# Raw z blocks copied out of PSUM ahead of the scan, their sigmoid made inside it on ScalarE and GpSimd

## The chip, the core and the metric

The kernel runs on one core of a Trainium2 chip. The metric is the device time of one execution in microseconds (us). PE is TensorE (matmuls), DVE is VectorE, ACT is ScalarE, POOL is GpSimd, SP is SyncE, which here only issues DMAs.

## The reference, cut to what matters

One layer: a Mamba-like mixer (a selective scan), and behind it a mixture of 32 experts with a shared expert. Only the mixer is touched. With 4 sequences of 256 tokens (1024 tokens), 512 inner channels and 16 states:

```python
xz = xn @ in_proj_w.T
x_inner, z = split(xz)
xc = silu(conv(x_inner) + conv_b)
x_ssm = xc @ x_proj_w.T
dt = softplus(x_ssm[..., -1:] * dt_w + dt_b)
A = -exp(A_log)
h = exp(dt * A) * h + (dt * xc) * B
y = sum_n(h * C) + D_param * xc
y = y * silu(z)
out = y @ out_proj_w.T + residual
```

`silu(z)` is z times sigmoid(z). It is needed only where y is complete.

## The kernel before

The 512 inner channels are 4 blocks `q` of 128 partitions; a tile of one block is 128x1024 (all tokens). The scan has 64 units `u = 16 q + n`, one per block and state. A unit takes:

- on ACT `decay(u)` (L1061): `exp(dt * A)` into PSUM, banks 0 and 1 for even units, 2 and 3 for odd ones. It waits until the scan two units earlier has ended;
- on POOL `dbu_unit(u)` (L1303): `dbu = dtu * B`, into one of four buffers; it waits for the scan four units earlier;
- on DVE `scan(u)` (L1497), one instruction with decay and `dbu` as inputs, writing `hs`;
- then the product with C and the sum over the states. Even units are "turned": PE transposes `hs` (`turn_h`, L641), ACT copies the eight pieces out scaled by C (`turned_times_c`, L1071, line 1078) into `hct`, PE turns them back and adds them to y (`y_add_turned`, L652). Odd units: PE broadcasts C (`c_bcast`, L618), DVE multiplies (`times_c`, L1511), PE adds (`y_add`, L634).

PSUM banks 6 and 7 (`pair(3)`) collect y during the scan. Each engine runs its own list, in the order in which the code issues it. DVE: scan(u), and behind an even scan(u) the times_c of u - 1; behind the second scan of a block `gate_y` (L1516), which multiplies the finished y of the block before by `sz`. ACT, for each even u: the eight copies of u, the softplus steps of a later block (table `softplus_at`, L130), decay(u + 3), decay(u + 4). POOL, for each block: 16 products `dbu`, and between them four instructions for the next block: `low_bits` ahead of product 8 (10 in block 0), `corrected` ahead of 10 (11), `make_dt` ahead of 11 (12), `make_dtu` ahead of 14. `low_bits` waits for the softplus step that ACT makes at the third unit (u = 6 in block 0, u = 16 q + 2 behind). PE, for each odd u: turn_h(u + 1), y_add(u), sometimes y_skip (the D term), c_bcast(u + 2), y_add_turned(u + 1).

Ahead of the scan ACT has the softplus of block 0 (L1010), then `silu_z` of blocks 1 to 3 (L1006), which reads the projection from PSUM and writes `sz`. Silu lies in another activation table than Exp and Ln, so a table is loaded ahead of the three silus (it shows at L1008) and another behind them (L1059). Block 0's silu is made earlier. The projection of z1 lies in banks 2 and 3, z2 in 6 and 7, z3 in 4 and 5, so the silus also free the banks. PE waits for z2 (`s_z` at 3) before `c_turned` (L611), which turns C into bank 7; behind it on PE stand six warm-up matmuls (`keep_warm(WARM_SCAN, ...)`, L665, recorded at line 536, two passes each), then a wait for z3 and `turn_h(0)`. DVE makes `dt` of block 0 (L1492), `dtu` (L1524), then a memset of the first columns of the decay banks (L1528), `dbu` 0 (L1531), and starts the scan.

The expert weights are 32 DMAs issued by SP (`load_expert`, L466): 13 behind the scan, the others later; PE and ACT wait for them at the expert tiles (two experts a tile) in groups of `GROUP_E = 4`.

Of the kernel before, what the change touches and what calls it, by code (L numbers as in the profile page):

```python
# [18 lines left out]
ALU = mybir.AluOpType  # L19
ACT = mybir.ActivationFunctionType  # L20
# [12 lines left out]
NH = TOK // HALF  # L33
# [3 lines left out]
NQ = DI // P  # L37
NS = 16
# [3 lines left out]
E, I, SI = 32, 176, 352  # L42
# [19 lines left out]
assert TILES % AHEAD == 0  # L62
ROW = D + 2 * E
EARLY_E, SECOND_E, THIRD_E, FREE_E = 13, 17, 24, 30
GROUP_E = 4
XG, YB, WBUF = 4, 4, 4
BIG = 1.5 * 2 ** 23
BOUNDED = "DVE takes the minimum with the last expert, and a sum of zeros and ones is not negative"
# [45 lines left out]
UNITS = NS * NQ  # L114


def turned(u):

    return u % 2 == 0 and u < UNITS - 2
# [29 lines left out]
def build(nc, x, w_in, params, w_out, e_bias, w_shared, w_exp, ident_d, sel_row_d, sel_c_d, sums_d, iotas_d, out):  # L149
    with ExitStack() as ctx:  # L150
# [3 lines left out]
        def sem(name):  # L154
            return ctx.enter_context(nc.semaphore(name))
# [131 lines left out]
        def pair(k):  # L287
            return ps[:, 2 * k:2 * k + 2, :].rearrange("p a b -> p (a b)")
# [32 lines left out]
        s_tap2 = sem("second_tap_ready")  # L321
        s_add = sem("second_tap_added")
        s_xc = sem("xc_halves_ready")
        s_z = sem("silu_z_ready")
        s_xp = [sem(f"x_proj_done{h}") for h in range(NH)]
        s_xs = [sem(f"xs_ready{h}") for h in range(NH)]
        s_dtb = sem("dt_row_broadcast")
# [65 lines left out]
        s_te = sem("tile_experts_ready")  # L393
        s_con = sem("index_constants_loaded")
        s_rows = sem("token_rows_stored")
        s_wx = [sem(f"experts_loaded{g}") for g in range(E // GROUP_E)]
        s_gat = [sem(f"rows_gathered{k}") for k in range(XG)]
        s_sca = [sem(f"tile_stored{k}") for k in range(YB)]
        s_sx = sem("tile_destinations_ready")
# [25 lines left out]
        def _(sp):  # L425
# [38 lines left out]
                sp.dma_start(wraw[:, b, 0:GU_COLS], w_shared[b][:, 0:GU_COLS]).then_inc(s_wld[b], 16)  # L464

            def load_expert(e):  # L466
                sp.dma_start(wexp[:, e * WE:(e + 1) * WE], w_exp[e]).then_inc(s_wx[e // GROUP_E], 16)

            for e in range(EARLY_E):
                load_expert(e)  # L470
# [61 lines left out]
        def _(pe):  # L532
# [334 lines left out]

            def tile_gate_up(j, at):

                if 2 * j < E and 2 * j % GROUP_E == 0:  # L870
                    pe.wait_ge(s_wx[2 * j // GROUP_E], 16 * GROUP_E)
                pe.wait_ge(s_xt, j + 1)
                pe.wait_ge(s_sec, j + 1)
                if j >= 2:
                    pe.wait_ge(s_ht, j - 1)
                for k in range(KD):
                    for h in range(2):
                        mm = nc.tensor.matmul(ps[h * HR:(h + 1) * HR, GUB[j % 2], 0:GU],  # L878
                                              xt[:, j % 2, k * P + h * HR:k * P + (h + 1) * HR],
                                              second[:, j % WBUF, k * GU:(k + 1) * GU] if h else  # L880
                                              wexp[:, bass.ds(at + k * GU, GU)], start=(k == 0), stop=(k == KD - 1),
                                              skip_group_check=True)
                mm.then_inc(s_gu, 1)
# [63 lines left out]
        def _(act):  # L947
# [58 lines left out]
            def silu_z(j):  # L1006
                act.wait_ge(s_inp, NH * (NQ + j + 1))
                nc.scalar.activation(sz[:, j, :], pair(IN_SLOT[NQ + j]), ACT.Silu).then_inc(s_z, 1)  # L1008
# [44 lines left out]
            nc.scalar.activation(a_sb[:], par[:, OFF_AL:OFF_AL + NQ * NS], ACT.Exp).then_inc(s_ea, 1)  # L1053
            act.wait_ge(s_dtb, NH)
            softplus(0)
            silu_z(1)
            silu_z(2)
            silu_z(3)
            nc.scalar.preload_act_table_set("natural_log_exp_and_others")  # L1059

            def decay(u):  # L1061
                q = u // NS
                if u % NS == 0:
                    act.wait_ge(s_dt, q + 1)
                if u >= 2:
                    act.wait_ge(s_scan, u - 1)
                dst = pair(u % 2).rearrange("p (b s) -> p b s", b=BATCH)[:, :, 1:SEQ]
                src = dt[:, q % 2, :].rearrange("p (b s) -> p b s", b=BATCH)[:, :, 1:SEQ]
                nc.scalar.activation(dst, src, ACT.Exp, scale=a_sb[:, u:u + 1]).then_inc(s_da, 1)  # L1069

            def turned_times_c(u):  # L1071
# [3 lines left out]
                for t in range(NT):  # L1075
# [5 lines left out]
                    if t % TPH == TPH - 1:  # L1081
                        ins.then_inc(s_ev, 1)

            act.wait_ge(s_zero, 1)
            act.wait_ge(s_a, 1)
            decay(0)
            decay(1)
            act.wait_ge(s_ctp, 1)
            nc.scalar.copy(token_c[:], ps[:, 7, 0:NT * NX].rearrange("p (t n) -> p t n", t=NT)[:, :, NS:2 * NS]).then_inc(s_tc, 1)
            decay(2)  # L1090
            act.wait_ge(s_tc, 1)
            for u in range(0, UNITS - 2, 2):
                turned_times_c(u)
                block_of, steps = softplus_at(u)
                if block_of < NQ:
                    softplus(block_of, steps)
                decay(u + 3)
                if u + 4 < UNITS:
                    decay(u + 4)
# [107 lines left out]

            def copy_weights(j, at):

                if 2 * j < E and 2 * j % GROUP_E == 0:  # L1210
                    act.wait_ge(s_wx[2 * j // GROUP_E], 16 * GROUP_E)
                if j >= WBUF:
                    act.wait_ge(s_dn, j - WBUF + 1)
                nc.scalar.copy(second[:, j % WBUF, :], wexp[:, bass.ds(at, WE)]).then_inc(s_sec, 1)  # L1214
# [48 lines left out]
        def _(pool):  # L1263
# [54 lines left out]
            def make_dt(q):  # L1318
# [3 lines left out]
                    pool.wait_ge(s_dtu, q - 1)  # L1322
                nc.gpsimd.tensor_tensor(dt[:, q % 2, :], sp_relu[:], sp_abs[:], ALU.add).then_inc(s_dt, 1)

            for q in range(NQ):
                pool.wait_ge(s_dtu, q + 1)
                for k in range(NS):
                    if q == 0:
                        pool.wait_ge(s_bbc[b_piece(k)], 16)
                    if q + 1 < NQ:  # L1330
                        if k == (8 if q else 10):
                            low_bits(q + 1)
                        if k == (10 if q else 11):
# [65 lines left out]
        def _(dve):  # L1399
# [115 lines left out]

            def gate_y(q):  # L1516
                dve.wait_ge(s_y, NS * (q + 1))
                nc.vector.tensor_tensor(sz[:, q, :], pair(3), sz[:, q, :], ALU.mult).then_inc(s_yz, 1)

            correction(0)  # L1520
            corrected(0)
            make_dt(0)
            dve.wait_ge(s_dt, 1)
            nc.vector.tensor_tensor(dtu[:, 0, :], dt[:, 0, :], xc[:, 0, :], ALU.mult).then_inc(s_dtu, 1)  # L1524
            dve.wait_ge(s_z, 2)
            dve.wait_ge(act_sp, 5)

            nc.vector.memset(ps[:, 0:4, :].rearrange("p a (b s) -> p (a b) s", s=SEQ)[:, :, 0:1], 0.0).then_inc(s_zero, 1)  # L1528
            dve.wait_ge(s_bbc[0], 16)
            dve.wait_ge(s_dtu, 1)  # L1530
            nc.vector.tensor_tensor(dbu[:, 0, :], dtu[:, 0, :], bbc[:, 0, :], ALU.mult).then_inc(s_dbu0, 1)  # L1531
# [396 lines left out]
```

## Time and profile before

| what | value |
|---|---|
| time, median of 3 runs | 578.64 us (578.37 to 581.6) |
| the profiled execution | 582.65 us, span 580.8 us, granted PE clock 0.982 |
| PE busy | 527.4 us (91%) |
| DVE busy | 441.5 us (76%) |
| ACT busy | 368.8 us (63%) |
| POOL busy | 369.5 us (64%) |
| first scan unit starts, last stretch of the scan ends | 49.3 us, 238.2 us |

The span runs from the first to the last instruction of the profiled execution. Busy shares are means over stages with different limits: projections and convolution to 49 us, the scan to 238 us, routing to 308 us, the 80 expert tiles to about 545 us, the sums behind them.

### The profile page before, as it was taken

How to read it: one execution, taken by the hardware profiler on the slowest of the kernel's cores; microseconds unless marked ns; L12 is line 12 of the kernel's file. 1: busy time of each engine (PE TensorE's matmuls, PEld its weight loads, DVE VectorE, ACT ScalarE, POOL GpSimd, SP SyncE). 2: the span in 40 equal slices, each digit the busy share in tenths (PEclk: the TensorE clock that was granted, in tenths of full speed). 3: DMA queues.
4: the chain of work that ended last, by engine and by line, in shares of the span. 5: the costliest groups of instructions: out<-in, count | busy, mean ns of one | idle time of the engine just before them, and what ended most of it. 6: DMA issues, size and time to landing. Idle time of an engine off the chain costs nothing.

```text
span 580.8 us, 10376 instructions
## 1 busy us (share of the span) xinstructions
PE 527.4 (91%) x3207; PEld 338.7 (58%) x3207; DVE 441.5 (76%) x889; ACT 368.8 (63%) x683; POOL 369.5 (64%) x273
## 2 busy tenths in 40 slices
PE   6998987899899899998997989999999999999982
PEld 6655564577577567576893445555555454555761
DVE  6888978999999999795973547776776666666375
ACT  3779976988888677336435656666666665666121
POOL 1937699999999996200013557776777667776243
PEclk9999998999999999997998989999999999999998
DMA  7039100000000000796374842332334533333293
GB/s 225 2 115 437 78 1 1 1 1 1 1 1 2 0 1 1 267 395 227 126 279 170 271 149 90 110 98 89 101 123 140 156 103 117 104 99 88 97 412 145
DMA packets 23150, 70.00 MB, mean 121 GB/s; under 512 B 5639, under 2 KB 9525, under 8 KB 22584
## 3 DMA queue, kind: packets, MB, share of 16 engines
q1 hardware_dynamic: 13224, 43.35, 20.7%
q0 software_dynamic: 7680, 21.51, 12.1%
q10 hardware_dynamic: 2192, 4.46, 2.0%
q8 instruction: 28, 0.46, 0.3%
q14 instruction: 26, 0.21, 0.1%
HBM read 56.85 MB, written 14.55 MB: 123 GB/s over the span
## 4 chain that ended last, share of the span: by engine, by line
PE 24%; POOL 21%; DVE 18%; issue 18%; DMA 9%; ACT 9%; DVEq 0%; POOLq 0%; SPq 0%; ACTq 0%
POOL dbu L1306 10%; DVE hs L1508 7%; PE ps L878 6%; PE ps L901 5%; DMA xg<-token_rows,gidx 4%; POOL xg L1359 4%; PE ps L735 3%; DMA expert_rows<-yb,sidx 3%; POOL expert_rows L1366 2%; DVE hs L1514 2%; ACT hct L1078 2%; DVE cacc L1453 2%; PE ps L936 2%; PE ps L891 2%; PE ps L785 2%
## 5 line engine op out<-in xcount | busy, mean ns | idle before, releaser
L1306 POOL TENSOR_TENSOR dbu<-dtu,bbc 128x1024 f32<-128x1024 f32 x63 | 147.5, 2369 | 15.8 <-DMA bbc<-b_scratch 12.9
L1508 DVE TENSOR_TENSOR_SCAN hs<-ps,dbu 128x1024 f32<-128x1024 f32 x64 | 143.7, 2276 | 11.7 <-issue 4.8
L1359 POOL DMA_INDIRECT xg<-token_rows,gidx x80 | 78.8, 985 | 91.3 <-DVE gidx L1751 60.0
L1214 ACT COPY second<-wexp 128x1216 f32 x80 | 96.5, 1206 | 59.1 <-PE ps L901 53.3
L1366 POOL DMA_INDIRECT expert_rows<-yb,sidx x80 | 81.2, 1015 | 51.3 <-issue 27.5
L878 PE MATMUL ps<-wexp,xt 128*64 x320 | 110.1, 466 | 1.8 <-ACT xt L1200 1.2
L878 PE MATMUL ps<-second,xt 128*64 128x352 f32 x320 | 110.2, 467 | 0.0
L901 PE MATMUL ps<-wexp,hT 88*64 x320 | 86.4, 393 | 0.0
L901 PE MATMUL ps<-second,hT 88*64 88x256 f32 x320 | 86.4, 393 | 0.0
L1078 ACT ACTIVATE hct<-ps,token_c 128x128 f32<-128x128 f32 x248 | 67.5, 385 | 21.3 <-PE ps L647 21.1
L1069 ACT ACTIVATE ps<-dt,a_sb 128x1020 f32<-128x1020 f32 x64 | 71.7, 1145 | 12.1 <-DVE hs L1508 12.0
L1796 DVE COPY hT<-ps 88x256 f32<-88x256 f32 x80 | 33.6, 420 | 52.8 <-PE ps L891 52.5
L1770 DVE SCALAR_TENSOR_TENSOR ht<-ps,xg,sgt 64x176 f32<-64x176 f32 x160 | 63.9, 399 | 11.3 <-ACT sgt L1206 7.5
L878 PEld LDWEIGHTS ps<-wexp,xt 128*64 128x64 f32 x320 | 43.7, 138 | 39.2 <-issue 27.3
L637 PE MATMUL ps<-hs,idn 128*128 128x512 f32 x128 | 61.8, 606 | 0.8 <-DVE hs L1514 0.8
L659 PEld LDWEIGHTS ps<-idn,hct 128*128 128x128 f32 x496 | 60.5, 192 | 2.8 <-issue 0.3
L659 PE MATMUL ps<-idn,hct 128*128 128x128 f32 x496 | 60.4, 275 | 0.0
L901 PEld LDWEIGHTS ps<-wexp,hT 88*64 88x64 f32 x320 | 37.4, 136 | 25.4 <-issue 13.9
L1200 ACT COPY xt<-ps 128x256 f32<-128x256 f32 x80 | 29.8, 373 | 29.3 <-PE ps L865 29.3
L878 PEld LDWEIGHTS ps<-second,xt 128*64 128x64 f32 x320 | 43.7, 138 | 0.0
L647 PE MATMUL ps<-idn,hs 128*128 128x128 f32 x248 | 32.9, 275 | 11.7 <-DVE hs L1514 10.8
L865 PE MATMUL ps<-idn,xg 128*128 128x128 f32 x160 | 31.7, 280 | 8.7 <-DMA xg<-token_rows,gidx 8.5
(216 smaller groups left out, 856.3 us busy)
## 6 DMA issues: line engine op xcount, KB each, us to landing
wexp<-w_exp SPq DMA_DIRECT2D x32, 608.0 KB, 9.0
bbc<-b_scratch SPq DMA_DIRECT2D x1, 4096.0 KB, 17.3
yall<-expert_rows SPq DMA_DIRECT2D x8, 512.0 KB, 12.0
yall<-expert_rows ACTq DMA_DIRECT2D x8, 512.0 KB, 12.7
bbc<-b_scratch SPq DMA_DIRECT2D x1, 2048.0 KB, 14.0
bbc<-b_scratch SPq DMA_DIRECT2D x1, 1536.0 KB, 8.2
shared_hidden<-sg SPq DMA_DIRECT2D x1, 1536.0 KB, 6.6
h_back<-shared_hidden SPq DMA_DIRECT2D x6, 256.0 KB, 2.7
```

What stands on the lines that cost most here:

```text
L637: mm = nc.tensor.matmul(ps[:, 6 + h, :], idn[:], hs[:, u % 4, h * HALF:(h + 1) * HALF], start=False, stop=(u % NS == NS - 1), skip_group_c ...
L659: mm = nc.tensor.matmul(ps[:, 6 + t // TPH, t % TPH * P:(t % TPH + 1) * P], hct[:, u // 2 % 2, t * P:(t + 1) * P], idn[:], start=(u % NS = ...
L878: mm = nc.tensor.matmul(ps[h * HR:(h + 1) * HR, GUB[j % 2], 0:GU], xt[:, j % 2, k * P + h * HR:k * P + (h + 1) * HR], second[:, j % WBUF, ...
L901: mm = nc.tensor.matmul(ps[h * HR:(h + 1) * HR, YBB[j % 2], 0:D], hT[0:HI, j % 2, k * P + h * HR:k * P + (h + 1) * HR], second[0:HI, j % W ...
L1069: nc.scalar.activation(dst, src, ACT.Exp, scale=a_sb[:, u:u + 1]).then_inc(s_da, 1)
L1078: ins = nc.scalar.activation(hct[:, u // 2 % 2, t * P:(t + 1) * P], ps[:, 4 + t // TPH, t % TPH * P:(t % TPH + 1) * P], ACT.Copy, scale=to ...
L1214: nc.scalar.copy(second[:, j % WBUF, :], wexp[:, bass.ds(at, WE)]).then_inc(s_sec, 1)
L1306: nc.gpsimd.tensor_tensor(dbu[:, u % 4, :], dtu[:, u // NS % 2, :], bbc[:, u % NS, :], ALU.mult).then_inc(s_dbu, 1)
L1359: nc.gpsimd.indirect_dma_start(xg[:, j % XG, :], None, rows_d, bass.IndirectOffsetOnAxis(gidx[:, j:j + 1], 0)).then_inc(s_gat[j % XG], 16)
L1366: nc.gpsimd.indirect_dma_start(y_d, bass.IndirectOffsetOnAxis(sidx[:, j % YB:j % YB + 1], 0), yb[:, j % YB, :], None, bounds_check=YROWS - ...
L1508: nc.vector.tensor_tensor_scan(hs[:, u % 4, :], pair(u % 2), dbu[:, u % 4, :], 0.0, ALU.mult, ALU.add).then_inc(s_scan, 1)
L1770: last = nc.vector.scalar_tensor_tensor(out=ht[rows, j % 2, :], in0=ps[rows, GUB[j % 2], I:GU], scalar=xg[rows, j % XG, bass.ds(e + D, 1)] ...
```

## The change

Blocks 1 to 3 of z are copied from PSUM to `sz` as they are (`raw_z`), with the first decay ahead of the second copy and the second decay ahead of the third. Their sigmoid is made during the scan, in each of blocks 1 to 3, at units 4, 6 and 8 (`sigmoid_at`), between the copies and the decays of that unit: `exp(-z)`, then `ln(1 + that)`, then `exp(-that)`, all in the table of exponentials and logarithms, kept in block 0's `xc`, which is free by then. POOL multiplies `sz` by it ahead of the product of unit 13 of the block. `gate_y` and `gate_last` wait for that product. On DVE the memset moves ahead of `dtu`. POOL waits for `dbu` 0, which DVE makes, before its first product. The expert loads are waited for in groups of 8, 8, 4, 4, 4, 4.

```diff
--- before.py
+++ after.py
@@ -62,7 +62,7 @@
 assert TILES % AHEAD == 0
 ROW = D + 2 * E
 EARLY_E, SECOND_E, THIRD_E, FREE_E = 13, 17, 24, 30
-GROUP_E = 4
+LOADS = (range(8), range(8, 16)) + tuple(range(e, e + 4) for e in range(16, E, 4))
 XG, YB, WBUF = 4, 4, 4
 BIG = 1.5 * 2 ** 23
 BOUNDED = "DVE takes the minimum with the last expert, and a sum of zeros and ones is not negative"
@@ -114,6 +114,10 @@
 UNITS = NS * NQ
 
 
+def load_of(e):
+    return next(g for g, es in enumerate(LOADS) if e in es)
+
+
 def turned(u):
 
     return u % 2 == 0 and u < UNITS - 2
@@ -135,6 +139,12 @@
     if q == 0:
         return 1, {0: (0,), 2: (1, 2), 4: (3, 4), 6: (5,), 8: ()}[k]
     return q + 1, {0: (4,), 2: (5,), 4: (), 6: (), 8: ()}[k]
+
+
+def sigmoid_at(u):
+
+    q, k = divmod(u, NS)
+    return q, {4: 0, 6: 1, 8: 2}.get(k) if q else None
 
 
 def softplus_steps(q):
@@ -321,7 +331,9 @@
         s_tap2 = sem("second_tap_ready")
         s_add = sem("second_tap_added")
         s_xc = sem("xc_halves_ready")
-        s_z = sem("silu_z_ready")
+        s_z = sem("z_evicted")
+        s_sig = sem("sigmoid_step")
+        s_sz = sem("silu_z_ready")
         s_xp = [sem(f"x_proj_done{h}") for h in range(NH)]
         s_xs = [sem(f"xs_ready{h}") for h in range(NH)]
         s_dtb = sem("dt_row_broadcast")
@@ -393,7 +405,7 @@
         s_te = sem("tile_experts_ready")
         s_con = sem("index_constants_loaded")
         s_rows = sem("token_rows_stored")
-        s_wx = [sem(f"experts_loaded{g}") for g in range(E // GROUP_E)]
+        s_wx = [sem(f"experts_loaded{g}") for g in range(len(LOADS))]
         s_gat = [sem(f"rows_gathered{k}") for k in range(XG)]
         s_sca = [sem(f"tile_stored{k}") for k in range(YB)]
         s_sx = sem("tile_destinations_ready")
@@ -464,7 +476,7 @@
                 sp.dma_start(wraw[:, b, 0:GU_COLS], w_shared[b][:, 0:GU_COLS]).then_inc(s_wld[b], 16)
 
             def load_expert(e):
-                sp.dma_start(wexp[:, e * WE:(e + 1) * WE], w_exp[e]).then_inc(s_wx[e // GROUP_E], 16)
+                sp.dma_start(wexp[:, e * WE:(e + 1) * WE], w_exp[e]).then_inc(s_wx[load_of(e)], 16)
 
             for e in range(EARLY_E):
                 load_expert(e)
@@ -867,8 +879,8 @@
 
             def tile_gate_up(j, at):
 
-                if 2 * j < E and 2 * j % GROUP_E == 0:
-                    pe.wait_ge(s_wx[2 * j // GROUP_E], 16 * GROUP_E)
+                if 2 * j < E and 2 * j == LOADS[load_of(2 * j)][0]:
+                    pe.wait_ge(s_wx[load_of(2 * j)], 16 * len(LOADS[load_of(2 * j)]))
                 pe.wait_ge(s_xt, j + 1)
                 pe.wait_ge(s_sec, j + 1)
                 if j >= 2:
@@ -1053,10 +1065,23 @@
             nc.scalar.activation(a_sb[:], par[:, OFF_AL:OFF_AL + NQ * NS], ACT.Exp).then_inc(s_ea, 1)
             act.wait_ge(s_dtb, NH)
             softplus(0)
-            silu_z(1)
-            silu_z(2)
-            silu_z(3)
-            nc.scalar.preload_act_table_set("natural_log_exp_and_others")
+
+            def raw_z(j):
+                act.wait_ge(s_inp, NH * (NQ + j + 1))
+                nc.scalar.copy(sz[:, j, :], pair(IN_SLOT[NQ + j])).then_inc(s_z, 1)
+
+            def sigmoid_z(q, step):
+
+                act.wait_ge(s_yz, q)
+                act.wait_ge(s_sz, q - 1)
+                act.wait_ge(s_sig, 3 * (q - 1) + step)
+                if step == 0:
+                    ins = nc.scalar.activation(xc[:, 0, :], sz[:, q, :], ACT.Exp, scale=-1.0)
+                elif step == 1:
+                    ins = nc.scalar.activation(xc[:, 0, :], xc[:, 0, :], ACT.Ln, bias=1.0)
+                else:
+                    ins = nc.scalar.activation(xc[:, 0, :], xc[:, 0, :], ACT.Exp, scale=-1.0)
+                ins.then_inc(s_sig, 1)
 
             def decay(u):
                 q = u // NS
@@ -1081,10 +1106,13 @@
                     if t % TPH == TPH - 1:
                         ins.then_inc(s_ev, 1)
 
+            raw_z(1)
             act.wait_ge(s_zero, 1)
             act.wait_ge(s_a, 1)
             decay(0)
+            raw_z(2)
             decay(1)
+            raw_z(3)
             act.wait_ge(s_ctp, 1)
             nc.scalar.copy(token_c[:], ps[:, 7, 0:NT * NX].rearrange("p (t n) -> p t n", t=NT)[:, :, NS:2 * NS]).then_inc(s_tc, 1)
             decay(2)
@@ -1094,6 +1122,9 @@
                 block_of, steps = softplus_at(u)
                 if block_of < NQ:
                     softplus(block_of, steps)
+                of, step = sigmoid_at(u)
+                if step is not None:
+                    sigmoid_z(of, step)
                 decay(u + 3)
                 if u + 4 < UNITS:
                     decay(u + 4)
@@ -1207,8 +1238,8 @@
 
             def copy_weights(j, at):
 
-                if 2 * j < E and 2 * j % GROUP_E == 0:
-                    act.wait_ge(s_wx[2 * j // GROUP_E], 16 * GROUP_E)
+                if 2 * j < E and 2 * j == LOADS[load_of(2 * j)][0]:
+                    act.wait_ge(s_wx[load_of(2 * j)], 16 * len(LOADS[load_of(2 * j)]))
                 if j >= WBUF:
                     act.wait_ge(s_dn, j - WBUF + 1)
                 nc.scalar.copy(second[:, j % WBUF, :], wexp[:, bass.ds(at, WE)]).then_inc(s_sec, 1)
@@ -1322,6 +1353,11 @@
                     pool.wait_ge(s_dtu, q - 1)
                 nc.gpsimd.tensor_tensor(dt[:, q % 2, :], sp_relu[:], sp_abs[:], ALU.add).then_inc(s_dt, 1)
 
+            def silu_z(q):
+                pool.wait_ge(s_sig, 3 * q)
+                nc.gpsimd.tensor_tensor(sz[:, q, :], sz[:, q, :], xc[:, 0, :], ALU.mult).then_inc(s_sz, 1)
+
+            pool.wait_ge(s_dbu0, 1)
             for q in range(NQ):
                 pool.wait_ge(s_dtu, q + 1)
                 for k in range(NS):
@@ -1336,6 +1372,10 @@
                             make_dt(q + 1)
                         if k == 14:
                             make_dtu(q + 1)
+                        if k == 13 and q:
+                            silu_z(q)
+                    elif k == 13:
+                        silu_z(q)
                     if q or k:
                         dbu_unit(NS * q + k)
             def w_low_pool(slot, b):
@@ -1515,17 +1555,19 @@
 
             def gate_y(q):
                 dve.wait_ge(s_y, NS * (q + 1))
+                if q:
+                    dve.wait_ge(s_sz, q)
                 nc.vector.tensor_tensor(sz[:, q, :], pair(3), sz[:, q, :], ALU.mult).then_inc(s_yz, 1)
 
             correction(0)
             corrected(0)
             make_dt(0)
+            dve.wait_ge(s_z, 2)
+            dve.wait_ge(act_sp, 5)
+
+            nc.vector.memset(ps[:, 0:4, :].rearrange("p a (b s) -> p (a b) s", s=SEQ)[:, :, 0:1], 0.0).then_inc(s_zero, 1)
             dve.wait_ge(s_dt, 1)
             nc.vector.tensor_tensor(dtu[:, 0, :], dt[:, 0, :], xc[:, 0, :], ALU.mult).then_inc(s_dtu, 1)
-            dve.wait_ge(s_z, 2)
-            dve.wait_ge(act_sp, 5)
-
-            nc.vector.memset(ps[:, 0:4, :].rearrange("p a (b s) -> p (a b) s", s=SEQ)[:, :, 0:1], 0.0).then_inc(s_zero, 1)
             dve.wait_ge(s_bbc[0], 16)
             dve.wait_ge(s_dtu, 1)
             nc.vector.tensor_tensor(dbu[:, 0, :], dtu[:, 0, :], bbc[:, 0, :], ALU.mult).then_inc(s_dbu0, 1)
@@ -1546,6 +1588,7 @@
             def gate_last(h):
                 cols = slice(h * HALF, (h + 1) * HALF)
                 dve.wait_ge(s_y, NS * NQ + h)
+                dve.wait_ge(s_sz, NQ - 1)
                 nc.vector.tensor_tensor(sz[:, NQ - 1, cols], ps[:, 6 + h, :], sz[:, NQ - 1, cols],
                                         ALU.mult).then_inc(s_yz, 1)
 
```

## Rows read from the trace of the kernel before

**Rows 1.** Busy time of each engine by stretch (us from the span's start).

```profile
core 0: us, PE busy (x) PEld busy (x) DVE busy (x) ACT busy (x) POOL busy (x), PEclk, DMA share, GB/s
49.00:73.50 24.50, 21.53 (x119) 14.38 (x118) 23.04 (x12) 23.28 (x49) 19.05 (x9) 1.00 0.50 212
...
94.50:141.00 46.50, 43.36 (x250) 30.80 (x248) 45.27 (x26) 39.33 (x86) 46.38 (x21) 0.99 0.00 1
...
187.50:238.20 50.70, 47.05 (x273) 33.30 (x271) 50.70 (x29) 35.59 (x83) 39.44 (x17) 1.00 0.05 15
```

**Rows 2.** The chain of waits, 40 to 300 us: start, us, what.

```profile
52.63 0.21 ACT hct L1078
...
73.51 2.38 POOL sp_exp L1312
```

**Rows 3.** POOL's timeline: start, us, line, operation, count, idle before.

```profile
46.49 21.56 POOL L1306 TENSOR_TENSOR dbu<-dtu,bbc 128x1024 f32<-128x1024 f32 x9 [12.91 <-DMA bbc<-b_scratch]
...
138.53 23.35 POOL L1306 TENSOR_TENSOR dbu<-dtu,bbc 128x1024 f32<-128x1024 f32 x10
...
216.25 4.67 POOL L1306 TENSOR_TENSOR dbu<-dtu,bbc 128x1024 f32<-128x1024 f32 x2 [0.82 <-DVE hs L1508]
```

**Rows 4.** DVE's timeline, from dt of block 0 to unit 46.

```profile
43.46 1.23 DVE L1495 TENSOR_TENSOR dt<-sp_relu,sp_abs 128x1024 f32<-128x1024 f32 x1
...
46.05 1.23 DVE L1531 TENSOR_TENSOR dbu<-dtu,bbc 128x1024 f32<-128x1024 f32 x1
49.26 4.47 DVE L1508 TENSOR_TENSOR_SCAN hs<-ps,dbu 128x1024 f32<-128x1024 f32 x2 [1.98 <-ACT ps L1069]
...
121.64 4.46 DVE L1508 TENSOR_TENSOR_SCAN hs<-ps,dbu 128x1024 f32<-128x1024 f32 x2
...
140.96 2.29 DVE L1508 TENSOR_TENSOR_SCAN hs<-ps,dbu 128x1024 f32<-128x1024 f32 x1 [0.57 <-issue]
...
187.46 2.29 DVE L1508 TENSOR_TENSOR_SCAN hs<-ps,dbu 128x1024 f32<-128x1024 f32 x1 [0.56 <-issue]
```

**Rows 5.** ACT's timeline, ahead of the scan and at unit 20.

```profile
42.59 1.28 ACT L1008 ACT_TABLE_LOAD   x1
43.89 2.85 ACT L1008 ACTIVATE sz<-ps 128x1024 f32<-128x1024 f32 x3
...
48.05 2.15 ACT L1069 ACTIVATE ps<-dt,a_sb 128x1020 f32<-128x1020 f32 x2
...
119.11 1.16 ACT L1069 ACTIVATE ps<-dt,a_sb 128x1020 f32<-128x1020 f32 x1
120.64 1.12 ACT L1069 ACTIVATE ps<-dt,a_sb 128x1020 f32<-128x1020 f32 x1 [0.36 <-DVE hs L1508]
```

**Rows 6.** PE's timeline, ahead of the scan, near units 14 and 46.

```profile
45.88 0.68 PE L615 MATMUL ps<-idn,xs 33*128 33x33 f32 x8 [0.40 <-ACT sz L1008]
46.49 5.42 PE L536 MATMUL ps<-xc,idn 128*128 128x512 f32 x12
51.74 1.04 PE L647 MATMUL ps<-idn,hs 128*128 128x128 f32 x8
...
91.09 1.06 PE L647 MATMUL ps<-idn,hs 128*128 128x128 f32 x8 [3.82 <-DVE hs L1514]
91.99 3.17 PE L637 MATMUL ps<-hs,idn 128*128 128x512 f32 x4
...
191.01 1.06 PE L647 MATMUL ps<-idn,hs 128*128 128x128 f32 x8 [1.03 <-DVE hs L1514]
191.91 1.88 PE L637 MATMUL ps<-hs,idn 128*128 128x512 f32 x4
```

**Rows 7.** First use of the expert weights, and SP's issues of their later loads.

```profile
L878 PE MATMUL ps<-wexp,xt x320: 457/458/844, 308.0 to 538.4; 128*64 x160
...
272.62 18.23 SPq L467 DMA_DIRECT2D wexp<-w_exp  x10
```

**Rows 8.** Busy time by stretch, with the granted clock (columns as rows 1).

```profile
91.00:95.00 4.00, 3.91 (x13) 1.97 (x14) 2.68 (x2) 3.19 (x10) 4.00 (x3) 0.68 0.01 2
```

More of the change, by code:

```diff
@@ L1522, in _ @@
             make_dt(0)
-            dve.wait_ge(s_dt, 1)
-            nc.vector.tensor_tensor(dtu[:, 0, :], dt[:, 0, :], xc[:, 0, :], ALU.mult).then_inc(s_dtu, 1)
             dve.wait_ge(s_z, 2)
@@ L1528, in _ @@
             nc.vector.memset(ps[:, 0:4, :].rearrange("p a (b s) -> p (a b) s", s=SEQ)[:, :, 0:1], 0.0).then_inc(s_zero, 1)
+            dve.wait_ge(s_dt, 1)
+            nc.vector.tensor_tensor(dtu[:, 0, :], dt[:, 0, :], xc[:, 0, :], ALU.mult).then_inc(s_dtu, 1)
             dve.wait_ge(s_bbc[0], 16)
```

## The prediction

> **What bounds the kernel now.** I read the stretches of the scan first. Blocks of 16 units take 46.50 us each: unit 30 starts at 140.96 and unit 46 at 187.46 [rows 4]. From 94.5 to 141 POOL is busy 46.38 us of 46.50 and DVE 45.27 [rows 1], so both are full and POOL a little fuller. The rest of what DVE loses there is a wait of 0.57 us ahead of unit 30 and of 0.56 ahead of unit 46 [rows 4]. These two units need the product `dbu` that POOL makes right after the last of its four extra instructions (low_bits, corrected, make_dt, make_dtu): POOL starts `dbu` 30 at 138.53 [rows 3], one product lasts 2.33, and unit 30 starts 0.1 us after it is done. So POOL's order sets unit 30 and unit 46. Its arithmetic fits: 20 instructions of 2.33 make 46.6 us.
>
> The chain of waits says what comes ahead: from 52.63 it runs over ACT (c-scaled copies, softplus steps, decays) to 73.51, where POOL's low_bits for block 1 begins [rows 2]. Before that POOL has slack (19.05 us busy of 24.5 [rows 1]). After unit 46 DVE is the bound: 50.70 us busy of 50.70 while POOL has 39.44 [rows 1], and POOL waits 0.82 us for DVE once in each pair of units [rows 3].
>
> So three places count: the time at which ACT's chain starts (turn_h of unit 0), POOL's order up to units 30 and 46, and DVE's own pace behind.
>
> **The opening.** Removed on ACT, between the last softplus step (it ends where the table load starts, 42.59) and the first decay at 48.05: that load of 1.28 us, three silus of 2.85 in all from 43.89, and a second load, which fills the 1.31 us from 46.74 to 48.05 [rows 5]. Added: three copies of the same size from PSUM, of which no row has exactly this form; I take 0.95 to 1.02 us, as for the silus (2.85 over three), which bounds them closely.
> The first decay then waits for `dt`, ready on DVE at 43.46 + 1.23 = 44.69 [rows 4], and for the zeroed columns. The memset stands ahead of `dtu` now, so ACT starts the decay near 44.80; raw_z(1) (42.6 to 43.6) is done by then. DVE goes on with `dtu` and `dbu` 0, taken at 1.23 each, as `dbu` 0 today [rows 4]: to 47.3. The first scan starts near 47.3 instead of 49.26 [rows 4]: 1.95 us earlier.
>
> This gain doesn't go further than the first three scans. PE's c_turned needs bank 7, which holds z2, and raw_z(2) stands behind the first decay: it starts at about 45.85 (decay 1.05, half of 2.15 [rows 5]) and ends at 46.87. c_turned, today at 45.88 [rows 6], starts at 46.9: 1.0 us later. Behind it on PE's queue stand the 12 warm-up matmuls, 46.49 to 51.74, and only then turn_h(0), which begins at 51.74 with no idle time ahead of it [rows 6]: the warm-ups held it, not the scan. It moves to 52.75. ACT's copies of unit 0 wait for it (52.63 now, 53.65 then), and decays 3 and 4 stand behind them on ACT's queue. So unit 3, whose decay is one of these, starts 1.0 us later although units 0 to 2 were early, and every ACT piece to 73.51 [rows 2] moves by 1.0. Bounds: -1.95 (the first scan's gain carried on) and +1.25 (raw_z(1) and (2) each 0.1 slower than taken). I take +1.0, the chain of rows.
>
> **POOL's new wait** for `dbu` 0 (at its queue's head; all products wait behind it): its first product starts at about 47.35 instead of 46.49 [rows 3]. The idle time ahead of 73.51 (46.49 + 21.56 = 68.05 to 73.51, 5.46 us [rows 3, 2]) covers it, so 0; without this cover at most 0.9.
>
> **The three products on POOL**, `sz` times sigmoid, are of the form and size of its other instructions. Ten products take 23.35 us from 138.53 [rows 3]: 2.33 us each. In blocks 1 and 2 the product stands ahead of `dbu` 29 and `dbu` 45, thus ahead of the tight units 30 and 46: 2 x 2.33 = 4.66 us on the path. Bounds for one: 0 if DVE had lagged by so much anyway (it waits already, so I don't take it), 3.0 if it ran at the rate of the slowest POOL product, the first one beside DVE's `dbu` 0. The third stands ahead of `dbu` 61. By then POOL waits 0.82 us a pair for DVE [rows 3], and with four buffers `dbu` 61 may be made from unit 57's end on, 11 us (two pairs of 4.67 + 0.82 [rows 3]) before its scan needs it; product and `dbu`, with a wait for ACT of some 2.5 us, take about 7. So 0, or 2.33 if the cover were gone.
>
> Their wait for the three sigmoid steps: ACT stands behind the copies of unit 20 at 119.11 [rows 5], so behind those of unit 24, two pairs of 5.8 later, near 130.7, and its step is done by 131.8; POOL comes to the product two instructions ahead of 138.53, at 133.9. Both move together: 0. gate_y's new wait (the next scan is queued behind it) is answered before unit 30, and gate_y stands behind unit 33: 0.
>
> **The nine sigmoid steps on ACT** stand in units 4, 6 and 8 of blocks 1 to 3, where no softplus step is. One takes 0.95 us of the queue. The decay of unit 23 runs 119.11 to 120.27 and its scan starts at 121.64 [rows 5, 4]: 1.37 us of room, 0.4 left. The next decay waits 0.36 for DVE anyway [rows 5]. 0; without cover 0.5 for each of the three in block 3, where DVE has no slack: 1.5.
>
> **The regrouped expert loads.** Tile 0 waits for eight experts, tile 4 for 8 to 15. Those issued late (14 to 23) leave from 272.62 in 18 us, and the first gate matmul is at 308.0 [rows 7]; tile 4 is later still, so 0. No DMA issue changes place: SP's waits follow the last units and move with them.
>
> **Sum.** +1.0 (opening) + 4.66 (two products) = +5.7 us. The profiled execution (582.65, span 580.8) would become 588.3; it is 4.0 above the median of the runs, and that difference is not in the terms above, so on the median: 578.64 + 5.7 = **584.3 us**, 0.98% slower. About 1% (5.8 us) is what a measurement of this kernel can tell from no change, so the forecast stands just at that bound.
>
> **A longer pause of PE.** After 3.82 us of idle PE the four matmul passes of L637 at 91.99 took 3.17 us against 1.88 at 191.91 [rows 6]; the granted clock of 91 to 95 was 0.68 [rows 8], a mean over the two levels of 1.2 and 2.4 GHz. In the changed kernel PE idles some 3.4 us ahead of turn_h(30) and turn_h(46), where it idles 1.03 now [rows 6] (units 30 and 46 come 2.33 later behind the same work). No row has such a pause; I keep the full clock, as in the copies at 191.91. If it falls, the 1.3 us stand ahead of the C broadcast that times_c waits for; at unit 46 DVE has no slack behind, so 0.5 to 1.3 us there, less at unit 30.
> The Trainium skill ("TensorE: Matmul & The Clock Gate", Why this matters for your kernels) advises against idle gaps between matmul bursts, since the clock falls back after them; by it rival (d) below would be the forecast, 585.6. The pause ahead of 91.09 agrees with it; for the shorter one no run here shows it.
>
> **The rivals.**
> (a) DVE alone is the bound from the first scan on. The earlier first scan then comes through to the end and POOL's products go into its idle time: 578.64 - 1.95 = 576.7, faster. For it: DVE is busy 45.27 of 46.50. Against it: units 30 and 46 start just as POOL's product lands, and turn_h(0) hangs on the warm-ups. It decides at unit 0's copies on ACT: only if they start before 52.63 can the gain come through. Chance 0.05.
> (b) c_turned is not late (or the warm-ups don't hold turn_h), the products count: -1.95 + 4.66 = +2.7, 581.3. Chance 0.10.
> (c) The opening is 1.0 late, the products are hidden: 579.6. Against it the waits at 30 and 46. Chance 0.05.
> (d) PE's clock falls at the new pauses: 584.3 + 1.3 = 585.6, up to 586.9 with both. Chance 0.17.
> (e) The third product or the sigmoid steps of block 3 count too: 584.3 + 2.3 = 586.6. Chance 0.08.
> The forecast itself: 0.55, with 583.3 to 585.3 as its own range.
>
> **How the numbers follow.** The range reaches from (c), 579.5, to both upper cases with some of both costs, 588.0. It leaves out (a) and little more. Over 1% slower (above 584.4) are (d), (e) and not quite half of the forecast: 0.46. Within 1% are the rest of the forecast, (a), (b) and (c): 0.51. Faster by over 1% (below 572.9) has no mechanism here: 0.03.
>
> **What would show it.** Right: no table load between 42 and 48; first scan near 47.3; c_turned near 46.9, warm-ups without a gap, turn_h(0) near 52.75; low_bits of block 1 near 74.5; POOL's product between `dbu` 28 and 29, and unit 30 near 144.3; unit 46 near 193.1; the last scan 5.7 us later than now, with DVE full from unit 46 on. Wrong: turn_h(0) before 51.7; unit 30 moving by no more than low_bits of block 1 does; DVE waiting for ACT in block 3; L637 above 2.5 us near 147 or 194.

## The result and the profile after

| | before | changed |
|---|---|---|
| time, median of 6 runs each | 579.49 us | 586.26 us (584.2 to 589.89) |
| ratio | | 1.0123, 95% interval 1.0076 to 1.0169 |
| profiled execution | 582.65 us, span 580.8 | 587.72 us, span 585.8 |

The changed kernel is 1.2% slower, 6.8 us; 5.7 us were forecast. The scan is best measured from the start of block 0's `dt` on DVE, since a shift of all that lies ahead then drops out: unit 63 starts 192.4 us behind it before and 200.4 in the changed kernel, 8.0 more. In the profiled pair 2.6 us of it came back behind unit 63, almost all in the expert tiles (first to last gate matmul 315.4 to 543.5, 228.1 us, against 308.0 to 538.4, 230.4), where only the waits for the expert loads were regrouped. Within this stretch PE waited 3.9 us for gathered token rows in the kernel before (2.66 of it ahead of 339.99, behind which the granted clock was 0.66 from 340 to 345) and 2.5 us in the changed kernel, whose clock stayed at 1.00 behind these waits. The ten other kernels below run the same code there and took 226.0 to 231.0 us, so 230.4 and 228.1 both lie in this scatter; why the rows come at other times is open.

DVE's timeline in the changed kernel (start, duration, line, operation, idle time before and what ended it):

```profile
42.98 1.23 DVE L1535 TENSOR_TENSOR dt<-sp_relu,sp_abs 128x1024 f32<-128x1024 f32 x1
...
46.93 7.01 DVE L1548 TENSOR_TENSOR_SCAN hs<-ps,dbu 128x1024 f32<-128x1024 f32 x3
...
57.33 4.47 DVE L1548 TENSOR_TENSOR_SCAN hs<-ps,dbu 128x1024 f32<-128x1024 f32 x2 [0.39 <-ACT ps L1094]
...
139.01 2.29 DVE L1548 TENSOR_TENSOR_SCAN hs<-ps,dbu 128x1024 f32<-128x1024 f32 x1 [0.45 <-issue]
143.64 2.29 DVE L1548 TENSOR_TENSOR_SCAN hs<-ps,dbu 128x1024 f32<-128x1024 f32 x1 [2.34 <-ACT ps L1094]
...
192.92 2.29 DVE L1548 TENSOR_TENSOR_SCAN hs<-ps,dbu 128x1024 f32<-128x1024 f32 x1 [2.33 <-POOL dbu L1337]
...
202.56 1.22 DVE L1554 TENSOR_TENSOR hs<-hs,ps 128x1024 f32<-128x1024 f32 x1 [1.86 <-PE ps L636]
...
243.41 2.28 DVE L1548 TENSOR_TENSOR_SCAN hs<-ps,dbu 128x1024 f32<-128x1024 f32 x1
```

The first unit starts 3.95 us behind `dt` instead of 5.8, but unit 3 (57.33) at 14.35 instead of 13.5. The waits ahead of units 30 and 46, 0.57 and 0.56 in [rows 4], are 2.34 and 2.33 now (the first is put down to ACT, but the decay of this unit ended at 139.3; POOL's product is what came last, below). And times_c(47), which had no wait, waits 1.86 us for PE. POOL's timeline:

```profile
46.88 18.57 POOL L1337 TENSOR_TENSOR dbu<-dtu,bbc 128x1024 f32<-128x1024 f32 x8 [13.79 <-DVE dbu L1573]
...
73.88 2.37 POOL L1343 TENSOR_TENSOR sp_exp<-sp_w,sp_exp 128x1024 f32<-128x1024 f32 x1 [5.59 <-ACT sp_w L1046]
...
134.24 2.36 POOL L1358 TENSOR_TENSOR sz<-sz,xc 128x1024 f32<-128x1024 f32 x1
136.55 2.38 POOL L1337 TENSOR_TENSOR dbu<-dtu,bbc 128x1024 f32<-128x1024 f32 x1
138.87 2.37 POOL L1332 TENSOR_TENSOR dtu<-dt,xc 128x1024 f32<-128x1024 f32 x1
141.18 20.90 POOL L1337 TENSOR_TENSOR dbu<-dtu,bbc 128x1024 f32<-128x1024 f32 x9
...
183.53 2.36 POOL L1358 TENSOR_TENSOR sz<-sz,xc 128x1024 f32<-128x1024 f32 x1
...
231.07 2.37 POOL L1358 TENSOR_TENSOR sz<-sz,xc 128x1024 f32<-128x1024 f32 x1 [2.58 <-ACT xc L1083]
```

`dbu` 30 starts at 141.18 and ends near 143.5, just ahead of unit 30. The third product had to wait 2.58 us for ACT's last step, and no scan waited for it. PE's timeline, at the opening and around units 30 and 46:

```profile
46.44 0.68 PE L627 MATMUL ps<-idn,xs 33*128 33x33 f32 x8 [1.44 <-ACT sz L1071]
...
47.05 5.42 PE L548 MATMUL ps<-xc,idn 128*128 128x512 f32 x12
...
52.30 1.04 PE L659 MATMUL ps<-idn,hs 128*128 128x128 f32 x8
...
147.19 1.67 PE L659 MATMUL ps<-idn,hs 128*128 128x128 f32 x8 [3.35 <-DVE hs L1554]
148.66 3.00 PE L649 MATMUL ps<-hs,idn 128*128 128x512 f32 x4
...
196.47 1.94 PE L659 MATMUL ps<-idn,hs 128*128 128x128 f32 x8 [3.35 <-DVE hs L1554]
198.20 3.62 PE L649 MATMUL ps<-hs,idn 128*128 128x512 f32 x4
```

The same two instructions took 1.06 and 1.88 behind the pause of 1.03 us [rows 6]. Behind the new pauses of 3.35 they ran in part at the lower of the two clock levels, as the granted clock shows (the third number from the end; columns as [rows 1]):

```profile
147.00:153.00 6.00, 5.81 (x24) 3.96 (x25) 5.22 (x4) 5.03 (x12) 6.00 (x4) 0.72 0.00 0
196.00:203.00 7.00, 6.53 (x21) 4.01 (x22) 5.14 (x4) 4.63 (x11) 7.00 (x4) 0.56 0.00 0
```

ACT's timeline shows the opening from the other side, and what the second slow stretch did:

```profile
41.99 1.00 ACT L1071 COPY sz<-ps 128x1024 f32<-128x1024 f32 x1
44.32 1.12 ACT L1094 ACTIVATE ps<-dt,a_sb 128x1020 f32<-128x1020 f32 x1 [1.34 <-DVE ps L1568]
45.38 1.01 ACT L1071 COPY sz<-ps 128x1024 f32<-128x1024 f32 x1
...
137.09 2.19 ACT L1094 ACTIVATE ps<-dt,a_sb 128x1020 f32<-128x1020 f32 x2
...
206.50 2.17 ACT L1103 ACTIVATE hct<-ps,token_c 128x128 f32<-128x128 f32 x8 [4.63 <-PE ps L659]
```

The same copies (of unit 48) in the kernel before:

```profile
198.93 2.18 ACT L1078 ACTIVATE hct<-ps,token_c 128x128 f32<-128x128 f32 x8 [2.54 <-PE ps L647]
```

The table loads are gone, and the first decay waits 1.34 us for DVE's memset: time in which the copy of z2, issued behind it at 45.38, would have had room. At unit 48 ACT waits 4.63 us for PE, 2.1 longer than before.

### The profile page after: what moved, and what is told of

Read it like the earlier page. It is cut to its first block, busy times and chain, and to the rows that moved or that the text cites. A ratio compares the mean times of both kernels' runs of the same rounds, so it can differ in the third digit from the quotient of the medians.

```text
span 585.8 us, 10397 instructions
## 1 busy us (share of the span) xinstructions
PE 527.1 (90%) x3207; PEld 339.0 (58%) x3207; DVE 442.1 (75%) x889; ACT 373.5 (64%) x690; POOL 375.9 (64%) x276
## 4 chain that ended last, share of the span: by engine, by line
PE 41%; POOL 16%; DVE 13%; issue 10%; ACT 9%; DMA 9%; SPq 0%; DVEq 0%; POOLq 0%; ACTq 0%
PE ps L890 12%; PE ps L913 9%; POOL dbu L1337 9%; DMA xg<-token_rows,gidx 3%; PE ps L903 3%; PE ps L747 3%; DVE hs L1548 3%; ACT hct L1103 3%; DMA yall<-expert_rows 3%; PE ps L877 2%; PE ps L649 2%; DMA expert_rows<-yb,sidx 2%; ACT ps L1094 2%; DVE cacc L1493 2%; PE ps L797 2%
## 5 line engine op out<-in xcount | busy, mean ns | idle before, releaser
L649 PE MATMUL ps<-hs,idn 128*128 128x512 f32 x128 | 63.2, 618 | 0.3 <-DVE hs L1554 0.3
L913 PEld LDWEIGHTS ps<-wexp,hT 88*64 88x64 f32 x320 | 37.2, 136 | 25.1 <-issue 13.5
L659 PE MATMUL ps<-idn,hs 128*128 128x128 f32 x248 | 34.3, 283 | 17.2 <-DVE hs L1554 16.5
L659 PEld LDWEIGHTS ps<-idn,hs 128*128 128x128 f32 x248 | 28.2, 145 | 23.2 <-issue 23.2
```

The costliest lines, as they stand in the source:

```text
L649: mm = nc.tensor.matmul(ps[:, 6 + h, :], idn[:], hs[:, u % 4, h * HALF:(h + 1) * HALF], start=False, stop=(u % NS == NS - 1), skip_group_c ...
L913: mm = nc.tensor.matmul(ps[h * HR:(h + 1) * HR, YBB[j % 2], 0:D], hT[0:HI, j % 2, k * P + h * HR:k * P + (h + 1) * HR], second[0:HI, j % W ...
```

## The experiments

For each run, the start of a unit on DVE, counted from the start of block 0's `dt` (differences of the DVE timelines' start times, in us), and the ratio of its time to that of the kernel before:

| kernel | unit 3 | unit 14 | unit 15 | unit 30 | unit 46 | unit 63 | ratio (95%) |
|---|---|---|---|---|---|---|---|
| before | 13.50 | 51.00 | 54.32 | 97.50 | 144.00 | 192.40 | 1 |
| changed | 14.35 | 51.86 | 55.18 | 100.66 | 149.94 | 200.43 | 1.0123 (1.0076 to 1.0169) |
| e1_open | 12.88 | 50.38 | 53.70 | 99.20 | 149.55 | 198.75 | 1.0085 (1.0051 to 1.0118) |
| e2_skip | 14.36 | 51.87 | 55.19 | 100.69 | 149.52 | 197.93 | 1.0090 (1.0052 to 1.0127) |
| e3_noprod | 16.06 | 53.57 | 56.89 | 100.09 | 146.62 | 195.02 | 1.0025 (0.9997 to 1.0053) |
| e4_nosig | 14.35 | 51.83 | 55.71 | 99.01 | 145.50 | 193.90 | 1.0030 (0.9991 to 1.0068) |
| e5_late | 16.05 | 53.55 | 57.33 | 100.65 | 147.15 | 195.56 | 1.0040 (1.0010 to 1.0069) |
| e6_warm3 | 12.00 | 49.47 | 52.79 | 98.32 | 147.59 | 198.01 | 1.0095 (1.0058 to 1.0132) |
| e7_all | 11.98 | 49.46 | 52.78 | 96.00 | 142.52 | 190.92 | 0.9967 (0.9938 to 0.9995) |
| e8_all_skip | 11.98 | 50.99 | 54.61 | 99.66 | 146.15 | 194.55 | 1.0009 (0.9984 to 1.0034) |
| e9_keep6 | 12.84 | 50.36 | 54.20 | 97.52 | 144.03 | 192.43 | 0.9983 (0.9962 to 1.0003) |
| e10_warm4 | 11.98 | 49.45 | 52.77 | 95.98 | 142.50 | 190.90 | 0.9949 (0.9925 to 0.9974) |

The unit columns are of one profiled execution each; the ratios are of all runs. The intervals of e1_open, e2_skip and e6_warm3 overlap with that of the changed kernel, so what these three show rests on their profiles alone.

**e1_open: the opening.**

```diff
             raw_z(1)
+            raw_z(2)
             act.wait_ge(s_zero, 1)
             act.wait_ge(s_a, 1)
             decay(0)
-            raw_z(2)
```

> The changed kernel with the copy of z2 issued ahead of the first decay instead of behind it. If c_turned's wait for z2, with the warm-ups behind it, is what made the opening late: c_turned starts right behind the last projection matmul, 1.4 us earlier, turn_h(0) 1.4 us earlier (near 50.9), the first decay as before (it waits for DVE anyway), low_bits of block 1 and all behind it 1.4 us earlier, so the scan (from dt of block 0 on DVE, 42.98, to the start of unit 63, 243.41: 200.4 us in the changed kernel, 192.4 before) takes about 199.0. Rival, the opening is set by ACT's copies or by POOL's new wait: turn_h(0) moves but low_bits doesn't, 200.4.

Its PE timeline:

```profile
44.92 0.68 PE L627 MATMUL ps<-idn,xs 33*128 33x33 f32 x8
45.53 5.42 PE L548 MATMUL ps<-xc,idn 128*128 128x512 f32 x12
50.79 1.04 PE L659 MATMUL ps<-idn,hs 128*128 128x128 f32 x8
```

c_turned starts 1.5 us earlier and without a pause, turn_h(0) 1.5 earlier, and units 3, 14 and 30 follow by 1.47, 1.48 and 1.46 (table). So the late opening is c_turned's wait for z2 and the warm-ups behind it. Behind unit 30 the clock's share changes: the gain is 0.39 at unit 46 and 1.68 at unit 63, as L649 behind the two pauses of PE took 3.62 and 2.54 us here and 3.00 and 3.62 in the changed kernel.

**e2_skip: the clock.**

```diff
-                if u % NS in (3, 5, 7, 9):
+                if u % NS in (3, 5, 7, 9) and u // NS not in (1, 2):
                     y_skip(u // NS, (u % NS - 3) // 2)
                 c_bcast(u + 2)
                 y_add_turned(u + 1)
+                if u in (NS + 11, 2 * NS + 11):
+                    for piece in range(4):
+                        y_skip(u // NS, piece)
```

> The changed kernel with the eight y_skip matmuls of blocks 1 and 2 moved into the pauses of PE ahead of turn_h(30) and turn_h(46); no work is added or left out. In the changed kernel unit 46 starts 5.9 us later than before, counted from dt of block 0, and unit 63 8.0 later. If the 2.1 between them (and some 0.4 ahead of unit 46) come from the lower PE clock behind the two pauses of 3.35 us: the pauses shrink to 1.7, L649 behind them takes 1.88 again, and the scan takes 200.4 - 2.5 = 197.9 us. Rival, the clock is hidden and DVE lost the time to ACT's sigmoid steps or to POOL: L649 is fast again, but the scan stays near 200.4.

Its PE timeline:

```profile
143.80 1.89 PE L643 MATMUL ps<-xc,ddiag 128*128 128x256 f32 x8
147.30 1.06 PE L659 MATMUL ps<-idn,hs 128*128 128x128 f32 x8 [1.61 <-DVE hs L1557]
148.20 1.88 PE L649 MATMUL ps<-hs,idn 128*128 128x512 f32 x4
...
196.13 1.06 PE L659 MATMUL ps<-idn,hs 128*128 128x128 f32 x8 [1.63 <-DVE hs L1557]
197.03 1.88 PE L649 MATMUL ps<-hs,idn 128*128 128x512 f32 x4
```

With the pauses at 1.6 us both instructions are at their full-clock times (the granted clock is 1.00 from 147 to 153 and from 196 to 203), and the scan takes 197.93 us, 2.50 less: 0.45 between units 30 and 46 (149.52 - 100.69 against 149.94 - 100.66) and 2.08 between 46 and 63. The same work in another order gives that back, so it was the clock.

**e3_noprod and e4_nosig: the products, and ACT's steps.**

```diff
-                        if k == 13 and q:
-                            silu_z(q)
-                    elif k == 13:
-                        silu_z(q)
...
-                if q:
-                    dve.wait_ge(s_sz, q)
...
-                dve.wait_ge(s_sz, NQ - 1)
```

(ACT's wait for `s_sz` goes too; e4_nosig also drops the call of `sigmoid_z`.)

> The changed kernel without POOL's three products and the waits for them: silu(z) of blocks 1 to 3 is left at z, the sigmoid is made and not used. If POOL's order sets units 30 and 46: unit 30 2.3 us earlier, unit 46 4.7 earlier, and with the pauses gone the clock's 2.5 too: the scan takes 200.4 - 7.1 = 193.3 us, 0.9 above the kernel before (the opening). Rival, DVE is the bound and the products are hidden: at most the clock's 2.5 go, 197.9 or more.

> As the run without the products, and ACT's nine sigmoid steps are left out too (silu(z) of blocks 1 to 3 is left at z). If ACT's steps are hidden: the scan takes the same as without the products alone, 193.3 us within 0.3. Rival, each step delays a decay that DVE waits for, 0.5 us each where DVE is full: 1.5 to 4.5 us less than that run.

From unit 14 to 30 the two take 46.52 and 47.18 us, and from 30 to 46 46.53 and 46.49, against 48.80 and 49.28 in the changed kernel and 46.50 in the kernel before (the 47.18 holds 0.56 between units 14 and 15, behind block 0's pause of PE, where L649 took 3.62). So each product costs its 2.3 us ahead of units 30 and 46, and the clock's part goes with the pauses. The scan of e3_noprod is 1.7 longer than expected, all of it ahead of unit 3: here PE's clock fell some 2 us behind the pause of 1.44 us ahead of c_turned. That the pause did it isn't shown; four other kernels had a pause of 1.40 to 1.44 there and kept the clock. The granted clock of 48 to 56, which is 1.00 in the changed kernel's profile:

```profile
48.00:56.00 8.00, 7.77 (x20) 3.48 (x19) 6.53 (x3) 2.92 (x7) 8.00 (x4) 0.79 1.03 442
```

From unit 15 to 63 e3_noprod takes 138.13 us, e4_nosig 138.19 and the kernel before 138.08: nine more activations on ACT cost nothing that shows.

**e5_late: the products where POOL waits anyway.** gate_y multiplies y by the raw z, and POOL multiplies by the sigmoid in block 3.

```diff
+                    elif k in (7, 10, 13):
+                        silu_z({7: 1, 10: 2, 13: 3}[k])
...
+                if q < NQ - 1:
+                    pool.wait_ge(s_yz, q + 1)
-                nc.gpsimd.tensor_tensor(sz[:, q, :], sz[:, q, :], xc[:, 0, :],
+                nc.gpsimd.tensor_tensor(sz[:, q, :], sz[:, q, :], xc[:, q - 1, :],
...
             pe.wait_ge(s_scan, NS * NQ)
+            pe.wait_ge(s_sz, NQ - 2)
```

> The changed kernel, whole computation, with POOL's products of blocks 1 and 2 moved behind unit 46: gate_y multiplies y by the raw z, each block's sigmoid is kept in the xc of the block before, and POOL multiplies by it ahead of dbu 55, 58 and 61, where it waited for DVE; out_proj waits for the products. If only the products ahead of units 30 and 46 cost (and the clock behind the pauses that they make): the scan takes as long as without products, 193.3 us, or up to 1.7 more where PE's clock falls in the opening or at unit 14, and the time is some 7 us below the changed kernel, about 1 above the kernel before. Rival, three products in a row of 9 units make POOL the bound of block 3: DVE waits for dbu 61 to 63 and the scan takes 195 to 198.

POOL's timeline in block 3 (the row before the first product ends at 209.1):

```profile
209.09 2.37 POOL L1360 TENSOR_TENSOR sz<-sz,xc 128x1024 f32<-128x1024 f32 x1
211.41 7.01 POOL L1337 TENSOR_TENSOR dbu<-dtu,bbc 128x1024 f32<-128x1024 f32 x3
218.36 2.37 POOL L1360 TENSOR_TENSOR sz<-sz,xc 128x1024 f32<-128x1024 f32 x1
220.68 7.01 POOL L1337 TENSOR_TENSOR dbu<-dtu,bbc 128x1024 f32<-128x1024 f32 x3
227.61 2.39 POOL L1360 TENSOR_TENSOR sz<-sz,xc 128x1024 f32<-128x1024 f32 x1
229.93 7.03 POOL L1337 TENSOR_TENSOR dbu<-dtu,bbc 128x1024 f32<-128x1024 f32 x3
```

POOL's waits of 0.82 us [rows 3] are filled, and units 46 to 63 take 48.41 us, as before (48.40). The rival, POOL as the bound of block 3, is out. 1.7 us in the opening were lost again to the clock (unit 3 at 16.05). The time is 2.4 us above the kernel before in the median, where about 1 was expected.

**e6_warm3: the warm-ups.** `WARM_SCAN` is 3 instead of 6, nothing else.

> The changed kernel with three warm-up matmuls ahead of turn_h(0) instead of six. If the warm-ups behind the late c_turned hold turn_h(0): it starts 2.6 us earlier, near 49.7, unit 3 then waits for unit 2 instead and starts 2.3 earlier, and the scan takes 198.1 us. Rival, PE's clock needs the warm-ups behind the pause of 1.4 us ahead of c_turned: the matmuls of units 0 to 2 run at the lower level and give it back, 199.5 or more.

Unit 3 starts 2.35 earlier and the scan takes 198.01: as expected in the profile. The ratio, 1.0095 against 1.0123, doesn't tell the two kernels apart.

**e7_all, e9_keep6, e10_warm4: the edits together.** e1_open and e5_late together, with three, six and four warm-ups.

> The three together, whole computation: z2 copied ahead of the first decay, three warm-ups, products of blocks 1 and 2 behind unit 46. The opening is then 2.3 us shorter than in the changed kernel (1.4 shorter than before) and the products are free: the scan takes 200.4 - 2.3 - 7.1 = 191.0 us against 192.4 before, and the time is 1.4 below the kernel before, 577.5 where that takes 578.9. Rival, the parts collide (POOL, starting later than DVE's third unit, or a lower clock with few warm-ups): 193 or more, no gain over the kernel before.

> As the run with the three together, but with all six warm-ups: turn_h(0) then waits for them, near 50.8, and unit 3 starts 12.9 us behind dt instead of 12.0 (13.5 before). The scan takes 191.9 us with the full clock in the opening, 0.5 below the kernel before. If the few warm-ups made the clock fall behind them in some executions, it doesn't here, and the median is no worse than with three warm-ups although the best case is 0.9 longer. Rival, the warm-ups only delay: the median is 0.9 above the one with three.

> As the run with the three together, with four warm-ups: they end near 49.2, when the first scan unit ends, so nothing is delayed and PE has no pause there. Unit 3 starts 12.0 us behind dt and the scan takes 191.0 us if the clock stays up; the pause of 0.98 ahead of turn_h(0) that three leave is gone, so the clock falls less often in the opening, and the median is 0.5 to 1 below that with three. Rival, the clock falls because of the thin work of units 0 to 2, not the pause: no difference from three.

The PE timeline of e10_warm4, and its granted clock of 48 to 56:

```profile
45.06 0.68 PE L627 MATMUL ps<-idn,xs 33*128 33x33 f32 x8
45.67 3.70 PE L548 MATMUL ps<-xc,idn 128*128 128x512 f32 x8
49.45 1.06 PE L659 MATMUL ps<-idn,hs 128*128 128x128 f32 x8
```

```profile
48.00:56.00 8.00, 5.73 (x37) 3.98 (x36) 7.87 (x5) 6.44 (x13) 8.00 (x4) 1.00 1.05 452
```

With four, turn_h(0) follows the warm-ups without a pause just as unit 0 ends. e10_warm4 is faster than the kernel before by 0.5% (0.9949, at most 0.9974) and thus than the changed kernel. That four are better than three isn't shown: their scans are equal (190.90 and 190.92) and the intervals overlap. e9_keep6 isn't clear of the kernel before (up to 1.0003). In its profile the three more warm-ups only delay: unit 3 is 0.86 later than in e7_all. That they never keep the clock up isn't shown; with three it fell in the opening of e8_all_skip. The rest of its longer scan (192.43 against the 191.9 expected) lies between units 14 and 15, 3.84 us against 3.32, behind the pause of block 0.

**e8_all_skip: block 0's y_skip matmuls moved, to the wrong place.** e7_all with block 0's four y_skip matmuls moved from units 3 to 9 to a place behind unit 11:

```diff
-                if u % NS in (3, 5, 7, 9):
+                if u % NS in (3, 5, 7, 9) and u // NS:
...
                 y_add_turned(u + 1)
+                if u == 11:
+                    for piece in range(4):
+                        y_skip(0, piece)
```

> As the last one, and the four y_skip matmuls of block 0 moved into PE's pause of 3.8 us ahead of turn_h(14), behind which the kernel before and four of five runs so far ran PE at the lower clock. If that pause costs: unit 15 starts up to 0.6 us earlier counted from unit 14, and the scan takes 190.5 to 191.0 in every run. Rival, it is hidden: equal to the last one.

It lost 3.6 us in the scan against e7_all, and it didn't test what it was meant to. The pause of block 0 stands ahead of turn_h(12), not of turn_h(14): unit 12 waits for POOL's product (2.33 us, to 87.13), and turn_h(12) for the times_c behind it. The moved matmuls are issued behind y_add_turned(12), and so behind the pause. PE's timeline at the opening and around unit 12:

```profile
49.44 1.07 PE L659 MATMUL ps<-idn,hs 128*128 128x128 f32 x8 [0.99 <-DVE hs L1551]
...
52.98 3.62 PE L671 MATMUL ps<-idn,hct 128*128 128x128 f32 x16
...
90.68 1.94 PE L659 MATMUL ps<-idn,hs 128*128 128x128 f32 x8 [4.12 <-DVE hs L1557]
92.41 3.57 PE L649 MATMUL ps<-hs,idn 128*128 128x512 f32 x4
...
98.03 1.89 PE L643 MATMUL ps<-xc,ddiag 128*128 128x256 f32 x8
99.76 1.04 PE L659 MATMUL ps<-idn,hs 128*128 128x128 f32 x8
```

The pause is 4.12 us, longer than the 3.84 of e7_all, and the four y_skip (L643, eight passes) stand between it and turn_h(14) at 99.76, where PE was late already. The granted clock of 48 to 56 and 92 to 98 (e7_all has 1.00 in 48 to 56, and behind the pause 0.58 in 88 to 92):

```profile
48.00:56.00 8.00, 5.54 (x27) 4.30 (x26) 7.87 (x5) 6.37 (x12) 8.00 (x4) 0.71 1.05 450
92.00:98.00 6.00, 6.00 (x25) 3.61 (x25) 4.50 (x4) 5.10 (x11) 6.00 (x3) 0.68 0.00 0
```

In the opening its code is that of e7_all, and still the clock fell here and not there: unit 14 starts 1.5 us later. The other 2.1 us are lost between units 14 and 30, to the lower clock and the moved matmuls together; the run can't tell them apart. Whether y_skip in the pause ahead of turn_h(12) would help is untested.

## Why the prediction was right, and by how much it wasn't

It held in direction and range (579.5 to 588.0); its size was 5.7 us of 6.8 in the median, and of 8.0 in the profiled scan. By its steps:

- **The opening.** +1.0 was forecast; unit 3 and unit 14 start 0.85 later. c_turned, the warm-ups and turn_h(0) stand where they were put, 0.5 earlier throughout because `dt` is (turn_h(0) at 52.30 for 52.75). The order was the cause, as e1_open shows: taking the table loads off ACT helps the first three units only, because unit 3 hangs on PE.
- **POOL's new wait.** Hidden as forecast: low_bits still waits 5.59 us for ACT.
- **The products.** 4.66 forecast; 2.30 ahead of unit 30, and 2.78 ahead of unit 46, of which the clock has 0.45. e3_noprod takes both out. The third cost nothing; the wait for ACT ahead of it was 2.58 us, 2.5 having been estimated.
- **The sigmoid steps and gate_y's wait.** 0, as forecast (e3_noprod against e4_nosig). The regrouped loads were not tried by themselves; no wait for them shows.
- **The pause.** This is the term that was mis-sized: "I keep the full clock", that is 0, with 0.17 for the rival (d), priced at 1.3 to 2.6 us. It came in the profiled execution at both units, and by the prediction's own sign (L637 above 2.5 us near 147 or 194) it was wrong there: 3.00 and 3.62. e2_skip gives 2.5 us for it: 0.4 at the first and 2.1 at the second, more than the 1.3 of one instruction, since turn_h was slow as well and the C broadcast, times_c and the next turn stand behind both. The two differ mainly by how long the clock stayed low: in e1_open the first pair was the slower one (1.94 and 3.62 us), and against e2_skip units 30 to 46 took 1.5 longer and 46 to 63 0.8. e6_warm3 lost 0.4 and 2.0. So in three profiled executions the clock fell behind all six such pauses (3.34 to 3.39 us), at 2.3 to 2.5 us a scan. Sum with it: 0.85 + 4.6 + 2.5 = 8.0, the profiled scan. That the two profiled times differ by only 5.1 us, close to the 5.7, is luck: 2.6 us came back in the expert tiles.

The Trainium skill ("TensorE: Matmul & The Clock Gate", Why this matters for your kernels) had warned of such gaps, and by it the forecast would have been 585.6. The two stretches at 0.72 and 0.56 agree with it.

## What to carry to other kernels

On a saturated engine an added instruction costs its time where it stands ahead of the next item that someone waits for; look for the block in which that engine waits anyway and put it there, here by multiplying in another order. An instruction taken off one engine's queue gains only up to the next thing in that queue that another engine needs: put what frees a bank for others ahead of what must wait anyhow. And a new wait on a path that PE serves can make a pause in PE, whose price is the wait plus what the lower clock adds behind it; here that was 2.3 us a wait, and up to 2.1 on top. Before moving work into such a pause, find the instruction that ends it; e8_all_skip missed it by one turn.

## What the runs showed of the hardware that was not expected

The clock behind one and the same pause differs between the profiled executions. Ahead of turn_h(12) PE idles 3.82 us in the kernel before, in the changed kernel and in e4_nosig, with the same PE code up to there: behind it L637 (L649) took 3.17, 1.88 and 3.62 us. The pause of 1.4 us ahead of c_turned left the clock up in the changed kernel, e2_skip, e4_nosig and e6_warm3, and it fell behind that pause in e3_noprod and e5_late, for 1.7 us by unit 3. The Trainium skill (same page, What's actually happening) calls it run-variable how many matmuls pass before the full clock. The 1.88 to 3.62 us of L649 behind the same pause agree with it. The time goes with the clock: among the six runs of the changed kernel, the fastest, of 584.2 us, had a mean granted clock of 0.982, and the slowest, of 589.89, one of 0.967. So a profile of one execution shows one draw of what such pauses cost.
